# Spreading the first experts' gates in two strips of eight rows, and a newly computed order of steps, in a two-layer decoder on eight cores

## The chip, the cores and the metric

The kernel runs on the 8 cores of one Trainium2 chip. Each core takes 16 of the 128 sequences, so the cores do the same work on different data and exchange nothing. The time is that of the device in microseconds (us), for the slowest core. A core has TensorE (PE in the profile, its weight loads as PEld), VectorE (DVE), ScalarE (ACT), GpSimd (POOL) and SyncE (SP), which here only issues DMAs.

## The reference, cut to what matters

Two decoder layers, each of self-attention, cross-attention and a mixture of experts, each followed by a residual sum and a layer norm, on x of 128 x 64 x 128. The change touches the experts of the first layer:

```python
logits = cos_scores + route_scores                      # (b, s, 8)
gates = _top_k_softmax(logits, TOP_K)                   # two of eight are not zero
h = gelu(einsum('bsd,edh->bseh', x, w1) + b1)           # 8 experts x 64 hidden units
expert_out = einsum('bseh,ehd->bsed', h, w2) + b2
out = einsum('bse,bsed->bsd', gates, expert_out)
```

The kernel multiplies the 512 hidden units of a token by the gate of their expert ahead of the product with `w2`.

## The kernel before, in words

**Tiles and stages.** A core's 1,024 tokens are 8 tiles (t = 0 to 7) of 128 tokens. Each passes six stages: a0 (self-attention), g0 (cross-attention that gathers keys and values at computed places), f0 (experts), a1, a2 (attentions) and f1 (experts). Ahead of the tiles stand steps named p_ and r (positions) and w_ (weights prepared once).

**What sets the order.** A step is one function on one engine: `f0_gb` of tile 3, for example. `schedule()` plays all steps through in Python before the kernel is built. It holds a price in ns for each (`COST`: how long the engine is taken, and after how long the result is there), delays between engines, the eight PSUM banks, and a rank: `LEAD` times the tile number, plus `DEFER` of the step, minus the priced chain of work behind it. At each point the step that can start soonest goes first, and the rank decides between equals. The result is one fixed list per engine. Each engine works through its list in order and stands still where a step's inputs are not there, whatever comes behind.

**Banks.** A step on TensorE takes one bank ("M") or an even bank and the next one ("S") until its reader is done (`READ_BY`).

**The gates of f0.** `f0_gates` (DVE, L1695) makes 128 tokens x 8 gates. `f0_gT` (PE, L1096) turns them to 8 x 128, `f0_gTc` (ACT, L1370) copies them into `gates_cols`, the other 120 rows of which POOL has set to zero (L1913). `f0_gb` (PE, L1104) multiplies by `expert_rows`, which has 8 rows of its own and 120 of zeros: four matmuls of 128 rows, one for each 128 of the 512 hidden units, all to one bank. `f0_gated` (DVE, L1701) multiplies the hidden units by that bank.

**The loads on SP.** Once the positions are done, SP loads what the later stages need: `w_load` 0 is the spread matrix, 1 to 7 are seven slices of pack 3 (weights of f0 and a1), 8 to 12 five slices of pack 4 (weights of a2 and f1). Each waits until the one before has landed. Between them in the same list stands `g0_table` of a tile (L723): four DMAs that copy the keys and values of that tile into a table, after waiting for `g0_low` (DVE, L1589). Who uses the packs first: `w_down` (PE, L995) waits for all of pack 3; `w_bias` (ACT, L1221, which writes a2_bqm, shown as a_bqm in the trace) and `w_bx` 1 (POOL, L1794) wait for all of pack 4.

## Time and profile before

| | us |
|---|---|
| median of 3 runs (lowest to highest) | 343.96 (342.69 to 344.93) |
| the profiled execution | 342.87 |
| its span, slowest core (fastest core) | 340.6 (335.2) |
| PE busy | 293.5 |
| DVE busy | 265.1 |
| ACT busy | 239.4 |
| POOL busy | 201.1 |

The span is the time from the first to the last instruction of a core; some 2.3 us lie around it. TensorE is busiest over the whole span, but the share is a mean over stretches with different limits, so that the engines have to be read stretch by stretch. PEclk is the clock that TensorE was granted, as a share of 2.4 GHz: 0.50 is 1.2 GHz.

### The profile page before, as it was taken

How to read it: one execution, taken by the hardware profiler on the slowest of the kernel's cores; microseconds unless marked ns; L12 is line 12 of the kernel's file. 1: busy time of each engine (PE TensorE's matmuls, PEld its weight loads, DVE VectorE, ACT ScalarE, POOL GpSimd, SP SyncE). 2: the span in 40 equal slices, each digit the busy share in tenths (PEclk: the TensorE clock that was granted, in tenths of full speed). 3: DMA queues.
4: the chain of work that ended last, by engine and by line, in shares of the span. 5: the costliest groups of instructions: out<-in, count | busy, mean ns of one | idle time of the engine just before them, and what ended most of it. 6: DMA issues, size and time to landing. Idle time of an engine off the chain costs nothing.

```text
span 340.6 us, 13524 instructions; the slowest of 8 cores (335.2 to 340.6 us)
## 1 busy us (share of the span) xinstructions
PE 293.5 (86%) x5247; PEld 235.4 (69%) x5247; DVE 265.1 (78%) x783; ACT 239.4 (70%) x626; POOL 201.1 (59%) x423
## 2 busy tenths in 40 slices
PE   2999999997977898877997998998999998887681
PEld 1687667785867787776886886987779766654330
DVE  1466369796848494878699988789999999899994
ACT  2055678885788995989998798877998766554221
POOL 1940039986634819376757464778575476798532
PEclk9999999998599996989999999899999999997956
DMA  6500023331101010010101001000000000000000
GB/s 143 150 4 4 4 76 98 76 93 44 48 23 30 4 34 19 3 51 2 48 5 48 5 4 49 3 2 3 2 2 2 3 3 10 9 0 11 0 23 15
DMA packets 12694, 9.78 MB, mean 29 GB/s; under 512 B 1337, under 2 KB 12297, under 8 KB 12634
## 3 DMA queue, kind: packets, MB, share of 16 engines
q1 hardware_dynamic: 12634, 8.94, 10.0%
q8 instruction: 43, 0.70, 0.9%
q14 instruction: 17, 0.14, 0.1%
HBM read 5.29 MB, written 0.52 MB: 17 GB/s over the span
## 4 chain that ended last, share of the span: by engine, by line
PE 46%; DVE 29%; issue 10%; DMA 5%; ACT 5%; SPq 2%; POOL 2%; POOLq 0%; ACTq 0%; DVEq 0%
PE banks L1071 10%; PE banks L812 5%; PE banks L1056 5%; DVE rmax L1518 3%; PE banks L928 2%; DVE stat L1541 2%; SPq L723 2%; DMA pack<-in_pack 2%; PE banks L955 2%; PE banks L938 2%; ACT arena L1329 2%; PE banks L905 2%; PE banks L1132 2%; DVE hbuf L1551 2%; PE banks L1113 2%
## 5 line engine op out<-in xcount | busy, mean ns | idle before, releaser
L1329 ACT ACTIVATE arena<-banks 128x512 bf16<-128x512 f32 x80 | 45.0, 608 | 6.9 <-PE banks L1056 4.5
L1071 PE MATMUL banks<-arena 128*64 128x64 bf16 x1920 | 38.2, 199 | 5.9 <-issue 4.9
L1071 PEld LDWEIGHTS banks<-arena 128*64 128x64 bf16 x1920 | 35.2, 114 | 9.7 <-issue 8.1
L1872 POOL TENSOR_TENSOR slab<-slab,rmax 128x256 f32<-128x256 f32 x64 | 37.4, 614 | 7.0 <-DVE rmax L1518 7.0
L1860 POOL TENSOR_SCALAR rstd<-mv 128x1 f32<-128x1 f32 x56 | 12.4, 221 | 46.6 <-DVE mv L1542 44.6
L1861 POOL TENSOR_TENSOR rstd<-rstd,mhalf 128x1 f32<-128x1 f32 x56 | 31.6, 564 | 4.7
L1884 POOL TENSOR_TENSOR arena<-slab,hbuf 128x320 f32<-128x320 f32 x32 | 26.4, 858 | 11.9 <-ACT slab L1340 7.7
L1896 POOL TENSOR_TENSOR arena<-slab,mix 128x320 f32<-128x320 f32 x32 | 23.5, 774 | 16.2 <-DVE mix L1667 16.2
L1276 ACT ACTIVATE x<-hbuf,mv,rstd 128x128 f32<-128x128 f32 x48 | 23.7, 502 | 13.1 <-POOL mv L1865 12.8
L1340 ACT COPY slab<-banks 128x320 f32<-128x320 f32 x64 | 26.6, 434 | 7.8 <-PE banks L1071 6.8
L1056 PE MATMUL banks<-arena,spread 81*128 81x128 f16 x320 | 27.1, 232 | 2.7 <-ACT arena L1329 0.9
L955 PE MATMUL banks<-v,slab 128*64 128x36 f32 (+2 forms) x640 | 23.6, 227 | 2.8 <-issue 1.6
L1056 PEld LDWEIGHTS banks<-arena,spread 81*128 81x128 f16 x320 | 22.0, 105 | 5.9 <-issue 4.8
L955 PEld LDWEIGHTS banks<-v,slab 128*64 128x64 f32 x640 | 21.0, 138 | 6.7 <-issue 4.3
L1272 ACT COPY slab<-banks 128x512 f32<-128x512 f32 x40 | 22.7, 594 | 4.0 <-PE banks L938 3.8
L928 PE MATMUL banks<-slab 64*64 64x256 f32 (+1 forms) x384 | 22.9, 355 | 2.0 <-DVE slab L1526 1.2
L938 PE MATMUL banks<-pack,slab 128*128 128x128 f32 x160 | 23.7, 288 | 1.1 <-ACT slab L1266 0.6
L1266 ACT ACTIVATE slab<-slab 128x1024 f32<-128x1024 f32 (+1 forms) x24 | 22.1, 923 | 3.4 <-POOL slab L1872 2.5
L938 PEld LDWEIGHTS banks<-pack,slab 128*128 128x128 f32 x160 | 18.7, 147 | 4.0 <-issue 2.7
L1855 POOL TENSOR_TENSOR slab<-slab,half 128x256 f32<-128x256 f32 x8 | 4.9, 612 | 25.0 <-ACT slab L1189 22.5
L1518 DVE TENSOR_REDUCE rmax<-slab 128x16 f32<-128x1024 f32 x16 | 19.1, 1206 | 0.0
L1132 PE MATMUL banks<-pack,xT 128*128 128x512 f32 x32 | 18.8, 724 | 0.0
(247 smaller groups left out, 802.7 us busy)
## 6 DMA issues: line engine op xcount, KB each, us to landing
pack<-in_pack SPq DMA_DIRECT2D x10, 200.0 KB, 2.5
arena<-arena SPq DMA_DIRECT2D x16, 96.0 KB
arena<-arena SPq DMA_DIRECT2D x16, 94.5 KB
pack<-in_pack SPq DMA_DIRECT2D x1, 568.5 KB, 6.5
x<-in_x SPq DMA_DIRECT2D x2, 256.0 KB, 4.2
slab<-in_ctx SPq DMA_DIRECT2D x1, 512.0 KB, 7.5
out<-x SPq DMA_DIRECT2D x8, 64.0 KB, 1.5
pack<-in_pack SPq DMA_DIRECT2D x1, 464.5 KB, 5.4
```

The costliest lines, as they stand in the source:

```text
L928: mm = pe.matmul(ps[r, at:at + (P if l == "a1" else 256)], *pe_in, start=(l != "a0"), stop=(l != "a0" or c == 1))
L938: mm = pe.transpose(ps[:, i * P:(i + 1) * P], probs[t][:, n * P:(n + 1) * P], ident)
L955: mm = pe.matmul(ps[b * S:(b + 1) * S, n * PV_PAIRS[l] * w:n * PV_PAIRS[l] * w + wide], probsT[t][:, turned, b * S:(b + 1) * S], v[:, at:a ...
L1056: mm = pe.matmul(ps[:, i * P:(i + 1) * P], spread_w[:, n * P:(n + 1) * P], idxT[t][:, half, :], start=True, stop=True)
L1071: mm = pe.matmul(ps[b * S:(b + 1) * S, k * 64:(k + 1) * 64], onehot[t][:, n % 4 * NK + k, b * S:(b + 1) * S], rhs, start=(part == 0), stop ...
L1132: mm = pe.matmul(ps[:, at], xT[t], W["f1_w"][:, at], start=True, stop=True)
L1329: act.activation(onehot[t][:, at:at + 4, :].rearrange("p n q -> p (n q)"), ps, ACT.Relu).then_inc(did[f"g0_hot{u}"], 1)
L1340: act.copy(samp[t][:, n * 20:(n + 1) * 20, :].rearrange("p n w -> p (n w)"), ps[:, 0:NK * 64]).then_inc(did[f"g0_samc{n}"], 1)
L1518: dve.tensor_reduce(rmax[t], probs[t].rearrange("p (h r) -> p h r", r=S), AX, ALU.max).then_inc(did[f"{l}_max"], 1)
L1861: ins = pool.tensor_tensor(rstd[t][:, 1:2], rstd[t][:, 0:1], mhalf[:, :], ALU.pow)
L1872: ins = pool.tensor_tensor(by_head[:, at], by_head[:, at], spread(rmax[t][:, at], 2, S), ALU.subtract)
L1884: ins = pool.tensor_tensor(dst[:, n, :, h, :], kin[:, n, :, h, 0:D8], spread(by_query[:, n, h, :], 2, 2 * NK), ALU.mult)
```

## The change

It spreads the gates with 8 rows instead of 128. The gates are written twice (columns 0 to 7 and 64 to 71 of `small`), turned in one go to rows 0 to 7 and 64 to 71, and a second copy of `expert_rows` is loaded to rows 64 to 71 by one more DMA behind the last slice of pack 3. The four matmuls run in two strips of rows, each strip to a bank of its own, so that `f0_gb` takes a pair of banks. POOL's memset is gone, and with it a wait of ACT. The planner gets new prices for all steps, new `DEFER` values and an offset for each stage and tile (`NUDGE`), and so all lists are new; the steps on each engine stay the same in number. Of the tables, a few rows stand for the rest.

```diff
-    ("f0_gT", PE, ["f0_gates"], "M f0_gT"), ("f0_gTc", ACTE, ["f0_gT"]), ("f0_gb", PE, ["f0_gTc"], "M f0_gb"),
+    ("f0_gT", PE, ["f0_gates"], "M f0_gT"), ("f0_gTc", ACTE, ["f0_gT"]), ("f0_gb", PE, ["f0_gTc"], "S f0_gb"),
...
-    "f0_lg": (175, 293), "f0_h": (987, 1109), "f0_gT": (163, 273), "f0_gb": (968, 1057), "f0_o": (1117, 1280),
+    "f0_lg": (196, 328), "f0_h": (974, 1057), "f0_gT": (162, 270), "f0_gb": (440, 560), "f0_o": (1189, 1333),
-    "f0_rstd": (1170, 1228), "a1_rstd": (1300, 1240), "a2_xb": (351, 409), "a2_rstd": (1179, 1228),
-    "f1_rank": (600, 690), "f1_rstd": (1199, 1223), "g0_table": (300, 2800), "out": (100, 1600), "a1_qc": (264, 372),
+    "f0_rstd": (1200, 1235), "a1_rstd": (1200, 1235), "a2_xb": (351, 410), "a2_rstd": (1193, 1228),
+    "f1_rank": (649, 820), "f1_rstd": (1295, 1235), "g0_table": (3000, 5000), "out": (600, 2200), "a1_qc": (250, 372),
-    "w_load": (150, 2500),
+    "w_load": (650, 3000),
...
+def nudge(step):
+
+    return NUDGE.get(step[0].split("_")[0], (0,) * TILES)[step[1]]
...
-    rank = {k: (LEAD * k[1] if k[0] in by_tile else 0) + DEFER.get(k[0], 0) - chain(k) for k in steps}
+    rank = {k: (LEAD * k[1] + nudge(k) if k[0] in by_tile else 0) + DEFER.get(k[0], 0) - chain(k) for k in steps}
...
-LEAD = 4050
+LEAD = 3995
+NUDGE = {
+    "a0": (-6772, 14963, -280, 5167, 11964, 228, -1782, -1294),
+    "g0": (3495, -3802, -8105, -6165, -7561, -742, -8643, 2506),
+    "f0": (-6487, 1943, -7119, 2293, 364, 4985, 8397, 5267),
+    "a1": (5390, -4793, -166, 353, -1201, -5198, -6631, 3942),
+    "a2": (5369, 1789, 10695, 7880, 8916, 12035, 11748, 11703),
+    "f1": (2124, 5233, 16808, 2971, 18096, -13816, -4481, 16291),
+}
 FIRST = {"r": 2500}
...
-    "w_zero": -1083, "w_half": 8080, "w_bias": 9883, "w_table": 28086, "c_xT": 30000, "c_xTc": -4386, "rt": -30000,
+    "w_up": 5224, "w_upc": -2259, "w_bx": 30000, "w_bv": -5120, "w_bvc": 18974, "w_bo": -30000, "w_boc": 4749,
+    "w_load": 26408, "w_zero": -24838, "w_half": -10054, "w_bias": -9671, "w_table": 30000, "c_xT": 29141,
...
-        small = per_tile(sb("small", [P, TILES, NS]))
+        small_all = sb("small", [P, TILES * NS + 2 * S - NS])
+        small = [small_all[:, t * NS:(t + 1) * NS] for t in range(TILES)]
...
+        gates_twice = [small_all[:, t * NS:t * NS + 2 * S].rearrange("p (a n) -> p a n", a=2)[:, :, 0:E] for t in range(TILES)]
...
-                eng.wait_ge(pack_loaded[n], 16 * max(1, sum(load[0] == n for load in LATE_LOADS)))
+                eng.wait_ge(pack_loaded[n], 16 * (max(1, sum(load[0] == n for load in LATE_LOADS)) + (n == 3)))
...
-                            sp.wait_ge(pack_loaded[before], 16 * sum(load[0] == before for load in LATE_LOADS[:n]))
+                            sp.wait_ge(pack_loaded[before], 16 * (sum(load[0] == before for load in LATE_LOADS[:n]) + (n - 1 == LAST_LOAD[3])))
...
+                    if n == LAST_LOAD[3]:
+                        at = sum(width for _, _, width in PACKS[3][:[name for name, _, _ in PACKS[3]].index("expert_rows")])
+                        sp.dma_start(packs[3][S:S + E, at:at + 4 * P], A["pack3"][0:E, at:at + 4 * P]).then_inc(pack_loaded[3], 16)
...
-                    pe.transpose(ps[0:E, 0:P], gates[t], ident).then_inc(full, 1)
+                    n = S + E if l == "f0" else E
+                    pe.transpose(ps[0:n, 0:P], small[t][:, 0:n], ident).then_inc(full, 1)
 
                 def spread_gates(t):
 
+                    weights(pe, 3)
                     pe.wait_ge(*done("f0_gTc", t))
-                    pe.wait_ge(*emptied("f0_gb", t))
+                    for half in range(2):
+                        pe.wait_ge(*emptied("f0_gb", t, half))
                     ps, full = slot("f0_gb", t), filled("f0_gb", t)[0]
-                    for c in range(4):
-                        mm = pe.matmul(ps[:, c * P:(c + 1) * P], whole["expert_rows"][:, c * P:(c + 1) * P], gates_cols[t],
-                                       start=True, stop=True)
+                    for c in range(2):
+                        for strip in range(2):
+                            rows = slice(S * strip, S * strip + E)
+                            of = 2 * strip + c
+                            mm = pe.matmul(ps[:, strip * UNITS + c * P:strip * UNITS + (c + 1) * P],
+                                           whole["expert_rows"][rows, of * P:(of + 1) * P], gates_cols[t][rows, :], start=True, stop=True)
                     mm.then_inc(full, 1)
...
-                    pe.matmul(ps[:, 0:D], gates_cols[t], whole["f0_b2"], start=False, stop=True).then_inc(full, 1)
+                    pe.matmul(ps[:, 0:D], gates_cols[t][0:E, :], W["f0_b2"], start=False, stop=True).then_inc(full, 1)
...
-                    if l == "f0":
-                        act.wait_ge(*done("f0_rnorm", t))
-                    act.copy((gates_cols[t] if l == "f0" else latT[t])[0:E, :], ps[0:E, 0:P]).then_inc(did[f"{l}_gTc"], 1)
+                    n = S + E if l == "f0" else E
+                    act.copy((gates_cols[t] if l == "f0" else latT[t])[0:n, :], ps[0:n, 0:P]).then_inc(did[f"{l}_gTc"], 1)
...
-                    dve.tensor_scalar(gates[t], lg[:, 40:48], lg[:, 49:50], None, ALU.mult).then_inc(did["f0_gates"], 1)
+                    dve.tensor_scalar(gates_twice[t], spread(lg[:, 40:48], 1, 2), lg[:, 57:58], None, ALU.mult).then_inc(did["f0_gates"], 1)
...
-                    dve.tensor_tensor(hT[t], hT[t], ps, ALU.mult).then_inc(did["f0_gated"], 1)
+                    by_strip = lambda a: a.rearrange("p (s n) -> p s n", s=2)
+                    dve.tensor_tensor(by_strip(hT[t]), by_strip(hT[t]), by_strip(ps)[:, :, 0:2 * P], ALU.mult).then_inc(did["f0_gated"], 1)
...
-                    pool.memset(gates_cols[t], 0.0)
```

What moves, at the places that the prediction speaks of. First SP's list, where the loads meet the tables (L715 and now L729 are slices of packs 3 and 4, L723 and L740 the four DMAs of one tile's table). Before:

```order
L715 DMA pack3<-in_pack3 128x400 x6
L715 DMA pack3<-in_pack3 128x356
L715 DMA pack4<-in_pack4 128x400 x2
L723 DMA arena<-arena 64x3x256
L723 DMA arena<-arena 63x3x256
L723 DMA arena<-arena 64x3x256
L723 DMA arena<-arena 63x3x256
L715 DMA pack4<-in_pack4 128x400 x2
L715 DMA pack4<-in_pack4 128x338
```

Now:

```order
L729 DMA pack3<-in_pack3 128x400 x6
L740 DMA arena<-arena 64x3x256
L740 DMA arena<-arena 63x3x256
L740 DMA arena<-arena 64x3x256
L740 DMA arena<-arena 63x3x256
L729 DMA pack3<-in_pack3 128x356
L732 DMA pack3<-in_pack3 8x512
L729 DMA pack4<-in_pack4 128x400
...
L729 DMA pack4<-in_pack4 128x400 x3
L729 DMA pack4<-in_pack4 128x338
```

The table of tile 0 stands ahead of the last slice of pack 3, and the four DMAs left out ahead of the last four slices of pack 4 are the table of tile 1. L732 is the new DMA.

Second, ACT's list around `w_bias`, the first user of pack 4. Before:

```order
L1295 COPY pack3<-banks 128x512
L1276 ACTIVATE x<-hbuf,mv,rstd 128x128
L1210 COPY cT<-banks 128x128
L1221 ACTIVATE a2_bqm<-half2,pack4 128x2
L1320 ACTIVATE arena<-arena,mhalf 128x80
L1321 ACTIVATE arena<-arena,mhalf 128x80
```

Now, at the same place and further down (row 109 of the list, against row 46 before):

```order
L1318 COPY pack3<-banks 128x512
L1295 COPY slab<-banks 128x512
L1238 COPY xT<-banks 128x128
L1295 COPY slab<-banks 128x512
L1233 COPY cT<-banks 128x128
L1343 ACTIVATE arena<-arena,mhalf 128x80
...
L1368 ACTIVATE small<-small 128x80
L1244 ACTIVATE a2_bqm<-half2,pack4 128x2
```

`w_bias` (L1221, now L1244) has left the place ahead of the g0 work of tile 0 (L1320, now L1343) and stands behind the exponentials of tile 1 in g0 (L1368).

Third, PE's list around `w_down` (L995, now L1012), the first user of pack 3. Before:

```order
L905 MATMUL banks<-pack1,xT 64x64 x4
L928 MATMUL banks<-slab 64x256 x8
L974 MATMUL banks<-pack1,mix 128x128
L995 MATMUL banks<-pack0,pack3 64x128
L928 MATMUL banks<-slab 64x256 x8
L938 MATMUL banks<-pack0,slab 128x128 x16
```

Now:

```order
L955 MATMUL banks<-pack0,slab 128x128 x8
L945 MATMUL banks<-slab 64x256 x8
L955 MATMUL banks<-pack0,slab 128x128 x8
L945 MATMUL banks<-slab 64x256 x8
L871 MATMUL banks<-pack0,x 128x128
L1012 MATMUL banks<-pack0,pack3 64x128
```

`w_down` stands eight steps later: behind two more products of scores (L928, now L945), four more steps of transposed probabilities (L938, now L955), the first transpose of g0 (L854, now L871) and some small ones. On DVE, `g0_low` of tile 0 (L1589), for which the first table waits, has three steps fewer ahead of it: `a0_lift` 5 (L1510), `a0_inner` 0 (L1556 and L1559) and `a0_add` 1 (L1551). ACT's list has 15 table loads against 13.

## Rows read from the trace of the kernel before

**Rows 1.** Spans and granted clock of two cores (span, clock)

```profile
core 2: 335.2 us, clock 0.950
core 4: 340.6 us, clock 0.941
```

**Rows 2.** Busy time by stretch, core 4 (from:to, length, each engine's busy us, PEclk, DMA)

```profile
82.00:160.00 78.00, 67.56 (x1596) 58.65 (x1596) 54.65 (x165) 65.83 (x181) 44.87 (x88) 0.87 0.09 23
160.00:320.00 160.00, 145.46 (x2270) 118.16 (x2270) 144.97 (x433) 123.16 (x318) 105.87 (x228) 0.98 0.04 11
```

**Rows 3.** Core 4's timeline of ACT (start, length, what, idle before and its releaser)

```profile
76.75 0.27 ACT L1210 COPY cT<-banks 128x128 f32<-128x128 f32 x1 [0.55 <-PE banks L848]
80.47 0.30 ACT L1221 ACTIVATE a_bqm<-half,pack 128x2 f32<-128x2 f32 x1 [3.46 <-DMA pack<-in_pack]
```

**Rows 4.** Core 4's timeline of PE at the same place

```profile
79.18 0.27 PE L964 MATMUL banks<-pack,mix 128*128 128x128 f32 x1
81.56 0.30 PE L848 MATMUL banks<-pack,slab 128*128 128x128 f32 x1 [2.11 <-ACT xT L1215]
```

**Rows 5.** Busy time and clock of core 4 behind the gap

```profile
82.00:92.00 10.00, 9.58 (x146) 8.27 (x148) 6.84 (x23) 7.73 (x20) 6.71 (x16) 0.50 0.15 41
```

**Rows 6.** Core 4's timeline of SP, the DMA issues

```profile
67.00 0.33 SPq L715 DMA_DIRECT2D pack<-in_pack  x1
69.76 3.29 SPq L723 DMA_DIRECT2D arena<-arena  x4
73.10 0.48 SPq L715 DMA_DIRECT2D pack<-in_pack  x1
75.69 2.83 SPq L715 DMA_DIRECT2D pack<-in_pack  x2
```

**Rows 7.** Four lines on core 4 (ns least/median/most, first and last start)

```profile
L1221 ACT ACTIVATE a_bqm<-half,pack x1: 296/296/296, 80.5 to 80.5; 128x2 f32<-128x2 f32 x1
L1652 DVE TENSOR_REDUCE mix<-arena x8: 1475/1476/1479, 106.2 to 232.1; 128x160 f32<-128x1280 f32 x8
L1104 PE MATMUL banks<-slab,pack x64: 275/275/421, 161.9 to 263.9; 128*128 128x128 f32 x64
L1597 DVE TENSOR_TENSOR slab<-banks,small x5: 1204/1214/1215, 274.8 to 317.3; 128x1024 f32<-128x1024 f32 x5
```

**Rows 8.** The same four lines on core 2, and its clock from 80 to 90

```profile
L1221 ACT ACTIVATE a_bqm<-half,pack x1: 295/295/295, 79.4 to 79.4; 128x2 f32<-128x2 f32 x1
L1652 DVE TENSOR_REDUCE mix<-arena x8: 1474/1477/1479, 102.7 to 226.6; 128x160 f32<-128x1280 f32 x8
L1104 PE MATMUL banks<-slab,pack x64: 275/275/421, 156.5 to 258.4; 128*128 128x128 f32 x64
L1597 DVE TENSOR_TENSOR slab<-banks,small x5: 1206/1214/1215, 269.3 to 311.8; 128x1024 f32<-128x1024 f32 x5
80.00:90.00 10.00, 8.28 (x181) 7.03 (x182) 7.77 (x25) 9.96 (x27) 7.71 (x17) 1.00 0.15 41
```

**Rows 9.** DVE around g0_low of tile 0, core 4

```profile
67.80 0.46 DVE L1556 SCALAR_TENSOR_TENSOR hbuf<-hbuf,mv,pack 128x128 f32<-128x128 f32 x1
69.34 0.39 DVE L1589 TENSOR_TENSOR arena<-banks,arena 128x256 bf16<-128x256 f32 x1
70.78 1.22 DVE L1510 TENSOR_TENSOR slab<-banks,slab 128x1024 f32<-128x1024 f32 x1
```

**Rows 10.** PE around w_down, core 4

```profile
65.79 0.27 PE L995 MATMUL banks<-pack 128*64 128x128 f32 x1
65.99 1.09 PE L928 MATMUL banks<-slab 64*64 64x256 f32 x16
67.02 1.97 PE L938 MATMUL banks<-pack,slab 128*128 128x128 f32 x16
```

**Rows 11.** One f0_gb (L1104) and its follower in four quadrants, core 4

```profile
190.16 1.06 PE L1104 MATMUL banks<-slab,pack 128*128 128x128 f32 x8
191.15 0.67 PE L928 MATMUL banks<-slab 64*64 64x128 f32 x16
191.74 0.44 PE L1071 MATMUL banks<-arena 128*64 128x64 bf16 x16
```

**Rows 12.** Groups of instructions by line, core 4 (busy us, mean ns, idle before)

```profile
L1357 ACT ACT_TABLE_LOAD x6 | 7.7, 1283 | 0.1
L1913 POOL MEMSET slab<- 128x128 f32 x8 | 1.6, 203 | 0.2
```

More of the change, by code:

```diff
@@ L283 @@
 COST = {
-    "p_xT": (879, 1061), "p_qk": (859, 1023), "p_sq": (863, 1037), "p_bias": (239, 399), "p_sk": (1725, 1966),
-    "r": (1929, 2076), "rt": (873, 1037), "a0_s": (1024, 1094), "w_lenT": (214, 283), "a0_v": (361, 452),
-    "w_qT": (202, 273), "a0_pT1": (437, 600), "a0_pT0": (437, 600), "w_cnT": (133, 223), "w_off": (572, 642),
[11 rows of a table removed]
-    "p_sqc": (598, 682), "w_len": (5255, 5340), "r_cb": (1203, 1288), "a0_vc": (610, 554), "w_cn": (1240, 1325),
[6 rows of a table removed]
-    "f1_add": (742, 828), "p_xTc": (476, 586), "p_own": (577, 687), "p_skc": (1033, 1143), "r_ca": (959, 1073),
[13 rows of a table removed]
-    "w_zero": (5304, 5337), "w_css": (515, 557), "w_table": (1439, 1474), "a0_qm": (571, 612), "a0_sub": (2286, 2326),
[5 rows of a table removed]
-    "a2_k": (232, 387), "w_down": (182, 272), "w_downc": (157, 263), "w_up": (1037, 1127), "w_upc": (482, 592),
-    "a0_lift": (1141, 1216), "a0_max": (1126, 1206), "a2_lift": (1130, 1213), "a2_max": (1126, 1207),
-    "a2_sub": (2282, 2325), "f1_y": (1796, 1886), "f1_mix": (1130, 1217), "w_bx": (824, 859), "w_bv": (211, 281),
-    "w_bvc": (159, 266), "w_bo": (232, 387), "w_boc": (194, 281), "f1_sum": (3258, 3277), "f1_mix_all": (2387, 2475),
-    "w_load": (150, 2500),
+    "p_xT": (1024, 1114), "p_qk": (859, 1021), "p_sq": (847, 1106), "p_bias": (303, 505), "p_sk": (1746, 1969),
+    "r": (1911, 2020), "rt": (923, 1037), "a0_s": (1015, 1094), "w_lenT": (213, 283), "a0_v": (281, 452),
+    "w_qT": (202, 272), "a0_pT1": (437, 601), "a0_pT0": (437, 600), "w_cnT": (152, 223), "w_off": (480, 570),
[11 rows of a table added]
+    "p_sqc": (598, 680), "w_len": (3811, 4926), "r_cb": (1203, 1288), "a0_vc": (582, 550), "w_cn": (1015, 1152),
[6 rows of a table added]
+    "f1_add": (738, 823), "p_xTc": (476, 586), "p_own": (578, 688), "p_skc": (1031, 1141), "r_ca": (964, 1074),
[13 rows of a table added]
+    "w_zero": (5293, 5327), "w_css": (526, 561), "w_table": (1385, 1420), "a0_qm": (571, 612), "a0_sub": (2384, 2324),
[5 rows of a table added]
+    "a2_k": (276, 440), "w_down": (202, 272), "w_downc": (148, 258), "w_up": (1037, 1127), "w_upc": (476, 586),
+    "a0_lift": (1130, 1218), "a0_max": (1126, 1209), "a2_lift": (1131, 1214), "a2_max": (1103, 1207),
+    "a2_sub": (2283, 2325), "f1_y": (1723, 1885), "f1_mix": (1208, 1293), "w_bx": (807, 883), "w_bv": (210, 281),
+    "w_bvc": (156, 266), "w_bo": (325, 488), "w_boc": (194, 278), "f1_sum": (3243, 3284), "f1_mix_all": (2387, 2475),
+    "w_load": (650, 3000),
 }
@@ L1681, in route @@
                     ps = slot("f0_lg", t)
-                    link(dve.tensor_scalar(lg[:, 54:55], lg[:, 52:53], 1e12, None, ALU.min))
-                    link(dve.scalar_tensor_tensor(out=ps[:, 16:24], in0=ps[:, 0:E], scalar=lg[:, 54:55], in1=lg[:, E:2 * E],
+                    link(dve.tensor_scalar(lg[:, 62:63], lg[:, 60:61], 1e12, None, ALU.min))
+                    link(dve.scalar_tensor_tensor(out=ps[:, 16:24], in0=ps[:, 0:E], scalar=lg[:, 62:63], in1=lg[:, E:2 * E],
                                                   op0=ALU.mult, op1=ALU.add))
@@ L1692, in route_gates @@
                     link(dve.tensor_tensor(lg[:, 40:48], shifted[t], lg[:, 32:40], ALU.mult))
-                    link(dve.tensor_reduce(lg[:, 48:49], lg[:, 40:48], AX, ALU.add))
-                    link(dve.reciprocal(lg[:, 49:50], lg[:, 48:49]))
-                    dve.tensor_scalar(gates[t], lg[:, 40:48], lg[:, 49:50], None, ALU.mult).then_inc(did["f0_gates"], 1)
+                    link(dve.tensor_reduce(lg[:, 56:57], lg[:, 40:48], AX, ALU.add))
+                    link(dve.reciprocal(lg[:, 57:58], lg[:, 56:57]))
+                    dve.tensor_scalar(gates_twice[t], spread(lg[:, 40:48], 1, 2), lg[:, 57:58], None, ALU.mult).then_inc(did["f0_gates"], 1)
                 def gate_hidden(t):
@@ L1912, in norm_of_x @@
                     pool.wait_ge(*done("g0_rstd", t))
-                    pool.memset(gates_cols[t], 0.0)
-                    size, root = scratch[t][:, 52:53], scratch[t][:, 53:54]
+                    size, root = scratch[t][:, 60:61], scratch[t][:, 61:62]
                     pool.tensor_tensor(root, rstd[t][:, 0:1], rstd[t][:, 1:2], ALU.mult)
```

9 lines of the change are left out of this document (4 added, 5 removed), and 121 rows, old and new, of tables (COST, DEFER).

## The prediction

> **What bounds the kernel now.** I read the cores first. They do the same work, yet core 2 needs 335.2 us and core 4 340.6 [rows 1], and the slowest sets the time. Then the busy time by stretch [rows 2]: from 82 to 160 us DVE is busy 54.65 of 78 us (70%), from 160 to 320 us 144.97 of 160 (91%), and PE 145.46. So there is slack between the engines up to 160, and little behind it.
>
> Four landmarks tell what that means for the end [rows 7, 8]. From the first sum of f0's spread gates (L1104) to the first mixture of f1 (L1597) core 4 takes 274.8 - 161.9 = 112.9 us and core 2 269.3 - 156.5 = 112.8; from the last L1597 to the end 23.3 and 23.4. But from L1221 to the first L1104 core 4 takes 161.9 - 80.5 = 81.4 us and core 2 156.5 - 79.4 = 77.1. The 5.4 us between the cores are all there when the first L1104 starts, and none is won back. **What is lost ahead of 160 us is paid in full at the end**, and so what is won there should be too.
>
> The largest wait in that part is one thing. ACT comes to `w_bias` (L1221) at 77.0 and stands 3.46 us for the last slice of pack 4 [rows 3]. Behind it in ACT's list is the work of g0, and PE, which waits for ACT, stands 2.11 us [rows 4]. Behind that gap PE's granted clock is 0.50, 1.2 GHz, from 82 to 92 us, with PE busy 9.58 of the 10 us [rows 5]. Core 2 has the same gap but keeps 1.00 from 80 to 90, and reaches the first L1652 23.3 us after L1221 against 25.7 on core 4 [rows 7, 8]: 2.4 us are the price of the low clock. The wait itself comes from SP's list: two slices of pack 4 are issued, the last at 67.00; then SP waits for `g0_low` 0, which ends at 69.73 [rows 9], issues four DMAs of the table (3.3 us), and only then the last three slices, from 73.10, 2.6 us apart [rows 6]. The planner of before counted 300 ns of SP for a table; the rows have 3.29 us, about the length of ACT's wait. The new price is 3000.
>
> **The change, part by part.** The sum is made against the profiled execution, 342.87 us. That is 1.1 us under the median of 343.96.
>
> *`w_bias` moves from row 46 to row 109 of ACT's list.* All that stood behind it, the work of g0 on tile 0, no longer waits for pack 4. Pack 4 itself lands later: its last four slices now wait for table 1. `w_bx` 1 on POOL, the other user, stands behind three more of the 2.3 us subtractions. Should pack 4 be later than about 88 us, that wait comes back on POOL. Won: PE's gap, **-2.1 us**; bounds 0 (another input is late at the same place) and 3.5 (the whole of ACT's wait).
>
> *The low clock behind that gap.* Without the gap the ten microseconds at 1.2 GHz should not come: **-2.4 us**. Bounds 0 (PE is left with another gap) and 4.8, half of PE's 9.58 busy us [rows 5]; I take the difference between the cores, since it holds the other engines' slack.
>
> *`w_down` behind the table.* The last slice of pack 3 now stands behind table 0, with one more DMA behind it, and PE waits for both at `w_down`. Before, `w_down` ran at 65.79 [rows 10]. Now PE has first four more steps of transposes (1.97 us, as the four at 67.02), two of scores (2 x 1.03) and small ones for some 1.5 us: it comes there at about 71.3. On the other side `g0_low` 0 has `a0_inner` 0 (67.80 to 69.34, 1.5 us), `a0_lift` 5 (1.22) and a small add (0.7) fewer ahead of it [rows 9], so it ends near 69.7 - 3.4 = 66.3. The table takes SP to 69.6, the slice lands 2.6 later at 72.2, the new DMA, issued 0.5 behind it, at 72.7. That is a wait of 1.4 us, but the steps ahead of `g0_low` on PE have moved forward as well. **+0.7 us**; bounds 0 and 1.4.
>
> *`f0_gb` in two strips.* Eight instructions take 191.15 - 190.16 = 0.99 us. Next to them sixteen of 128 columns in four quadrants of 64 rows take 191.74 - 191.15 = 0.59 [rows 11], four in each. Two strips have four each as well, so I count 0.59 for `f0_gb`: 0.40 saved for each of 8 tiles, 3.2 us of PE. It falls between 161.9 and 263.9 us [rows 7], where DVE is as full as PE [rows 2], so the end sees between 0 and 3.2; I take **-1.0**, nearer to 0, since none of this work leaves DVE.
> The Trainium skill ("TensorEngine Tiling (Array Packing)", Tiling Modes) says that a change of the tiling mode drains TensorE, which speaks against short runs in strips between full-height matmuls. The sixteen quadrant matmuls of rows 11 stand between two kinds of full height, and 0.59 us from start to start holds both changes; taken as a full 275 ns each [rows 7], 16 drains would cost 4.4 us and turn the saving into 1.2 us of loss on PE. By that rule the sum would be 1 to 2 us higher; the trace bears out the 0.59.
>
> *Two banks instead of one* for the time from `f0_gb` to `f0_gated`, *8 more columns* in `f0_gates`, *72 rows instead of 8* in the turn and the copy: 0, since the columns that stream stay the same or few. Hidden by DVE's own work ahead of `f0_gated`; if PE had to wait for the second bank, it would be up to one short DVE step (0.7) a tile. *POOL's memset* (8 x 203 ns, rows 12) goes: 0, POOL is at 66%.
>
> *Two more table loads on ACT*, 1,283 ns each [rows 12]: 2.6 us on an engine that is busy 123 of 160 us. **+1.0**, bounds 0 and 2.6.
>
> *All other moves.* The steps are the same, in another order on every engine. The rows give no sign of a gain or a loss: 0. Bounds: the 5.4 us by which cores differ with one and the same list, either way.
>
> Sum: 342.87 - 2.1 - 2.4 + 0.7 - 1.0 + 1.0 = 339.1. As the median lay 1.1 above the profiled run, the new one lies between 339.1 and 340.2. I say **339.3 us**.
>
> **The rivals.**
> *The gap moves on (same).* The new lists put some other engine still for two microseconds ahead of 160, and PE's clock falls as before. For it: the clock of core 4 averages 0.87 from 82 to 160 [rows 2], more than the one fall at 82 explains, so there are other gaps. Against: this one was the longest wait for a DMA and had a price that was wrong by a factor of ten. Then -2.1 and -2.4 are lost: 339.1 + 4.5 = 343.6.
>
> *Pack 3 is late (slower).* The place is `w_down` on PE. If `g0_low` 0 ends no sooner than before, at 69.7, the table holds SP to 73.1, the slice lands at 75.7 and the new DMA at 76.2. PE, there at 71.3, stands 4.9 us, with all of its list behind it, and the low clock follows for its 2.4: 7.3 us in place of the 4.5 that went. With the full 2.6 of the table loads and nothing from the strips: 342.87 + 7.3 - 4.5 + 2.6 = 348.3. It decides from some 2 us of wait on, the length of today's gap. Against it: three steps fewer ahead of `g0_low`, and slices now priced at 3000 ns against 2.6 us in the trace.
>
> *The lists fill the slack (much faster).* An offset for each stage and tile can feed DVE sooner. DVE idles 23.4 us between 82 and 160 [rows 2]; a quarter of it, 5.8 us, on top of the forecast gives 333.5. For it: that loss is paid in full at the end. Against: the moves are short, and the idle pieces are spread.
>
> **How the numbers follow.** Forecast 0.48, gap moves on 0.20, pack 3 late 0.13, slack filled 0.19. One per cent of 343.96, about what a measurement of this kernel tells from no change, puts the bounds at 340.5 and 347.4. The forecast's own ends (0 or 3.2 for the strips, 0 or 2.6 for the loads, 0 or 1.4 at `w_down`) give 337 to 342, four fifths of it under 340.5. Faster: 0.39 + 0.19 = 0.58. Same: 0.09 + 0.20 = 0.29. Slower: 0.13. The range reaches down into the filled slack and up over the moved gap: 332.5 to 345.5; it leaves out pack 3 late and the ends of the two others.
>
> **What would show it.** ACT has no wait of over 1 us for a pack at L1244, and PE none of 2 us near 80 us. PE's clock is 1.00 from 80 to 92 on most cores. The last mixture of f1 starts near 313 us on the slowest core instead of 317.3, and some 23 us remain behind it, as before. `w_down` (L1012) waits at most 1.4 us. Each group of eight L1127 takes about 0.6 us from start to start; 1.0 would mean that the strips don't overlap. ACT has 15 table loads. I am wrong if a new wait of 2 us stands in PE ahead of 160, or if DVE from 160 on is less full than 91%.

## The result, and the profile after

The change takes 346.93 us (median of 7 runs, 345.41 to 348.30), the kernel before 343.87 in the same job (342.02 to 344.99): a ratio of 1.0101, 95% interval 1.0064 to 1.0138. It is 1% slower, where 339.3 was forecast. The profiled execution took 346.56 us. Ratios and mean clocks here and below go by fast runs alone, since in some executions, of whichever kernel, the cores of one die get a lower clock and take longer.

The cores of the change, as in [rows 1]: span and mean granted TensorE clock.

```profile
core 0: 343.3 us, clock 0.937
core 1: 338.7 us, clock 0.958
...
core 4: 341.6 us, clock 0.948
...
core 7: 344.8 us, clock 0.932
```

Every core is longer than before, the slowest by 4.2 us. The line of busy times of the change (core 7):

```profile
PE 296.4 (86%) x5247; PEld 233.7 (68%) x5247; DVE 268.2 (78%) x783; ACT 242.2 (70%) x628; POOL 200.9 (58%) x415
```

DVE has the same 783 instructions and is busy 3.1 us more than in the page of before. ACT has two more instructions, the table loads.

The waits that the forecast rested on went as it said. ACT in the change (core 7; start, duration, [idle before and what ended it]), where `w_bias` (L1244) now stands:

```profile
118.83 0.27 ACT L1368 ACTIVATE small<-small 128x80 f32<-128x80 f32 x1 [0.57 <-DVE small L1680]
119.00 0.28 ACT L1244 ACTIVATE a_bqm<-half,pack 128x2 f32<-128x2 f32 x1
```

It waits for nothing; before, ACT stood 3.46 us there [rows 3]. PE at `w_down` (L1012), and PE's longest waits from 60 to 100 us (in total, times, longest):

```profile
71.22 0.27 PE L1012 MATMUL banks<-pack 128*64 128x128 f32 x1 [0.16 <-ACT slab L1295]
```
```profile
PE banks L1062 <- DVE arena L1662: 2.2, 2, 1.4
PE banks L1088 <- issue: 0.7, 1, 0.7
```

No wait for a DMA is left, and none of 2 us. The longest single one is 1.4 us. And the end came later all the same. PE's granted clock over the span, in 40 slices of 8.6 us:

```profile
PEclk9999999999898997699589999999999999987975
```

The digits under 8 (core 7) are the stretches from 134 to 144 and from 165 to 175 us, and the end. At the first of them stands a new wait of PE, for the end of `g0_index` on DVE (L1662):

```profile
134.44 0.72 PE L1062 MATMUL banks<-pack,arena 128*81 128x128 f32 x2 [2.10 <-DVE arena L1662]
```

It is on all 8 cores, 1.6 to 2.1 us long and ending between 133 and 136 us, and the clock falls there on all 8, for 6.8 to 10.2 us.

### The profile page after: what moved, and what is told of

It is laid out like the page before. It is cut to its first block, busy times and chain, and to the rows that moved or that the text cites. A ratio compares the mean times of both kernels' runs of the same rounds, so it can differ in the third digit from the quotient of the medians.

```text
span 344.8 us, 13511 instructions; the slowest of 8 cores (338.7 to 344.8 us)
## 1 busy us (share of the span) xinstructions
PE 296.4 (86%) x5247; PEld 233.7 (68%) x5247; DVE 268.2 (78%) x783; ACT 242.2 (70%) x628; POOL 200.9 (58%) x415
## 3 DMA queue, kind: packets, MB, share of 16 engines
q1 hardware_dynamic: 12650, 8.96, 10.2%
## 4 chain that ended last, share of the span: by engine, by line
PE 44%; DVE 34%; ACT 9%; issue 9%; DMA 1%; POOL 1%; SPq 0%; POOLq 0%; ACTq 0%; DVEq 0%
PE banks L1088 6%; PE banks L1073 4%; PE banks L829 4%; PE banks L955 3%; ACT arena L1352 3%; PE banks L972 3%; PE banks L945 2%; PE banks L1155 2%; DVE stat L1563 2%; DVE rmax L1540 2%; DVE slab L1535 2%; PE banks L1106 2%; DVE hbuf L1573 2%; PE banks L991 2%; ACT slab L1363 2%
## 5 line engine op out<-in xcount | busy, mean ns | idle before, releaser
L1352 ACT ACTIVATE arena<-banks 128x512 bf16<-128x512 f32 x80 | 43.8, 615 | 3.5 <-PE banks L1073 3.1
L1088 PE MATMUL banks<-arena 128*64 128x64 bf16 x1920 | 39.3, 200 | 6.1 <-issue 3.5
L1088 PEld LDWEIGHTS banks<-arena 128*64 128x64 bf16 x1920 | 36.2, 116 | 9.8 <-issue 7.5
L1363 ACT COPY slab<-banks 128x320 f32<-128x320 f32 x64 | 25.7, 436 | 6.3 <-PE banks L1088 5.9
L1073 PE MATMUL banks<-arena,spread 81*128 81x128 f16 x320 | 26.3, 233 | 3.1 <-ACT arena L1338 1.1
L955 PE MATMUL banks<-pack,slab 128*128 128x128 f32 x160 | 25.5, 293 | 0.2 <-ACT slab L1289 0.2
L945 PE MATMUL banks<-slab 64*64 64x256 f32 (+1 forms) x384 | 22.6, 352 | 2.5 <-ACT slab L1268 1.0
L955 PEld LDWEIGHTS banks<-pack,slab 128*128 128x128 f32 x160 | 19.5, 151 | 3.7 <-issue 1.9
```

The costliest lines, as they stand in the source:

```text
L945: mm = pe.matmul(ps[r, at:at + (P if l == "a1" else 256)], *pe_in, start=(l != "a0"), stop=(l != "a0" or c == 1))
L955: mm = pe.transpose(ps[:, i * P:(i + 1) * P], probs[t][:, n * P:(n + 1) * P], ident)
L1073: mm = pe.matmul(ps[:, i * P:(i + 1) * P], spread_w[:, n * P:(n + 1) * P], idxT[t][:, half, :], start=True, stop=True)
L1088: mm = pe.matmul(ps[b * S:(b + 1) * S, k * 64:(k + 1) * 64], onehot[t][:, n % 4 * NK + k, b * S:(b + 1) * S], rhs, start=(part == 0), stop ...
L1352: act.activation(onehot[t][:, at:at + 4, :].rearrange("p n q -> p (n q)"), ps, ACT.Relu).then_inc(did[f"g0_hot{u}"], 1)
L1363: act.copy(samp[t][:, n * 20:(n + 1) * 20, :].rearrange("p n w -> p (n w)"), ps[:, 0:NK * 64]).then_inc(did[f"g0_samc{n}"], 1)
```

## The experiments

Every ratio is to the kernel before, run in the same job. The clock is the mean granted clock of all cores over the runs that the ratios go by; DVE busy is the mean over the 8 cores of the profiled execution.

| kernel | ratio (95%) | clock | DVE busy |
|---|---|---|---|
| before | 1 | 0.940 | 264.4 |
| bias_later | 0.9932 (0.9900 to 0.9965) | 0.953 | 265.4 |
| gb_later | 0.9962 (0.9942 to 0.9983) | 0.949 | 265.2 |
| strips_alone | 1.0164 (1.0118 to 1.0211) | 0.931 | 265.2 |
| lists_alone | 1.0032 (1.0005 to 1.0059) | 0.953 | 268.2 |
| gelu_together | 1.0050 (1.0027 to 1.0074) | 0.952 | 268.3 |
| sub_light | 0.9922 (0.9892 to 0.9953) | 0.959 | 262.9 |
| bias_eight | 1.0079 (1.0050 to 1.0109) | 0.952 | 268.1 |
| rows_eight | 1.0270 (1.0223 to 1.0317) | 0.935 | 268.1 |
| full_twice | 1.0174 (1.0142 to 1.0206) | 0.950 | 267.9 |
| the change | 1.0101 (1.0064 to 1.0138) | 0.945 | 268.5 |
| after_again | 1.0104 (1.0057 to 1.0150) | 0.946 | 268.4 |
| strips_64 | 1.0128 (1.0094 to 1.0161) | 0.948 | 268.3 |
| strips_full_bias | 1.0184 (1.0145 to 1.0223) | 0.940 | 268.1 |
| strips_twice | 1.0164 (1.0131 to 1.0197) | 0.940 | 268.8 |
| one_strip | 1.0395 (1.0352 to 1.0438) | 0.927 | 268.4 |
| pool_noise | 1.0617 (1.0573 to 1.0662) | 0.918 | 267.6 |

### The two halves of the change, each alone

lists_alone is the kernel before with the new tables, lists and banks:

```diff
-        mm = pe.matmul(ps[:, strip * UNITS + c * P:...], whole["expert_rows"][rows, of * P:(of + 1) * P], gates_cols[t][rows, :], ...)
+        mm = pe.matmul(ps[:, c * P:(c + 1) * P], whole["expert_rows"][:, c * P:(c + 1) * P], gates_cols[t], ...)
```

> The prices, ranks and offsets of the change, and with them its lists and its banks to the last step, but the gates spread as before: four matmuls of 128 rows into one bank, eight columns in small, the memset on POOL, no second copy of expert_rows. If the lists made the change slow: 347 to 348.5 us (346.9 plus what the strips saved on PE). If the strips did (the pair of banks, the 16 columns, the extra DMA): 341 to 344, like before or under it. By the prediction's own sum it would be 340.3.

strips_alone is the change with the lists of before replayed:

```diff
+            if f"{k[0]}.{k[1]}" != PLAN[engine][len(order[engine])]:
+                continue
```

> The kernel of the change with the lists of before, written out step by step; only the banks are assigned anew, since f0_gb takes a pair. If the lists made the change slow: 342 to 344.5, since nothing else is left. If the strips did: 346 to 348. By the prediction's own sum it would be 342.9. A third way: the pair of banks comes free late in lists that were made for one bank; then PE shows waits ahead of the spread gates (L1127 and up) or of steps that use the other bank, and the time is 345 or more with the strips themselves as short as in the change (0.64 us).

Neither theory alone held. The lists cost 0.3% (1.1 us), the strips 0.7% on top of them and 1.6% in the old lists. That 1.6% is not the price of the strips alone, since the third way of the expectation is part of it. PE at a later group of strips in strips_alone, core 0:

```profile
214.69 0.71 PE L1270 MATMUL banks<-slab,pack 8*128 8x128 f32 x8 [0.99 <-DVE mv L1707]
```

By the code PE waits there for ACT's copy of the gates and for its two banks, so what it gets from DVE is a bank. This wait is 0.4 to 1.0 us, once on each core, and before has none at its later groups. Ahead of the first group PE stands 2.56 us for ACT's copy instead of 1.97.

Since the pair lists_alone and the change has one list, the start of the same DVE instruction can be set against itself. The mean lag of the change over the 8 cores is 0.3 us at 140 and 160 us, 1.75 at 172, 2.15 at 200, and 2.1 from there to the end. So nearly all that the strips cost in this profile is lost at one place, around the first `f0_gb`. PE there on core 7 of the change:

```profile
165.03 1.01 PE L1073 MATMUL banks<-arena,spread 81*128 81x128 f16 x8
165.97 1.22 PE L1127 MATMUL banks<-slab,pack 8*128 8x128 f32 x8
...
168.47 2.05 PE L1136 MATMUL banks<-pack,slab 128*128 128x128 f32 x8
170.45 0.79 PE L1138 MATMUL banks<-pack,slab 8*128 8x128 f32 x2
```

and the same steps on core 7 of lists_alone (L1116 spreads the gates, L1125 and L1127 are `f0_o`, in the change L1136 and L1138):

```profile
162.98 0.61 PE L1068 MATMUL banks<-arena,spread 81*128 81x128 f16 x8
163.42 1.11 PE L1116 MATMUL banks<-slab,pack 128*128 128x128 f32 x8
...
165.41 1.13 PE L1125 MATMUL banks<-pack,slab 128*128 128x128 f32 x8
166.37 0.39 PE L1127 MATMUL banks<-pack,slab 128*128 128x128 f32 x2
166.59 1.06 PE L1101 MATMUL banks<-xT,pack 128*128 128x128 f32 x8
```

The first eight instructions of `f0_o` take 2.05 us instead of 1.13: the change runs them at 1.2 GHz. In the change 5 of 8 cores fall between 163.8 and 168.1 us, in lists_alone 1 of 8, at 163.5 (two more at 158.5 and 159.5). On this core and on core 6 the fall begins 1.3 us before the first strip and lasts 10.2 us; the one of lists_alone begins 1.1 us before its first group and lasts 3.4. So the clock falls in this stretch without strips too, and what the profiles show with them is more falls and longer ones. The three cores of the change that do not fall there are 1, 2 and 4. The lag of 2 and 4 is -0.6 and 1.2 us at 155 us and within 0.2 us of that at 193; core 1 gains 1.6, and it is the one that falls in lists_alone. The five others lose 1.5 to 4.3 us in that stretch. On cores 2 and 4, then, the strips cost nothing and win nothing.

### What of the strips lowers the clock

```diff
 # strips_64: each strip has 64 rows, 56 of them zeros
-                            rows = slice(S * strip, S * strip + E)
+                            rows = slice(S * strip, S * strip + S)
 # strips_twice: each group issued twice
-                    for c in range(2):
+                    for c in (0, 1, 0, 1):
 # one_strip: all four products in rows 0 to 7
-                            rows = slice(S * strip, S * strip + E)
+                            rows = slice(0, E)
 # full_twice: on lists_alone, full height, each group twice
-                    for c in range(4):
+                    for c in (0, 1, 2, 3, 0, 1, 2, 3):
 # rows_eight: on lists_alone, eight rows, one after another
-    whole["expert_rows"][:, c * P:(c + 1) * P], gates_cols[t],
+    W["expert_rows"][:, c * P:(c + 1) * P], gates_cols[t][0:E, :],
```

> The kernel of the change, its lists and its two strips on two banks, but each strip with 64 rows (8 with gates, 56 with zeros in expert_rows) instead of 8, and the last product of f0_o over 128 rows as before; for that the memset on POOL and ACT's wait for it are back. In the change 5 of 8 cores fall to 1.2 GHz for 3.4 to 10.2 us near the first group of strips (163.8 to 168.1 us), with the four-matmul form in the same lists one of 8. If it is the few rows in use that let the clock fall: like lists_alone, 344.5 us or under, with at most 2 cores that fall between 160 and 175 us. If it is the shorter time in which TensorE is busy there, or something else of the strips: 346 to 347.5, 4 to 6 cores. If the falls there are chance: either, and the profile's count does not go with the time.

> The kernel of the change with each group of eight strip matmuls issued twice (the same values to the same banks): some 0.45 us more of TensorE work for each of 8 tiles, 3.6 us in all, in 8-row matmuls. If the clock falls near the first group because TensorE has too little to do there: fewer cores fall than in the change (2 or less) and the time is 344 to 346. If the rows in use matter: the same 5 cores or more, and 347 to 349.5. By the work alone, with no effect of the clock: 347 to 348.

> The kernel of the change, but all four products of the spread gates use rows 0 to 7, so that there is one strip of rows instead of two; both banks, the 16 columns, the turn of 72 rows and all lists stay. If two strips at once are what lowers the clock: 344 to 345, and the mean granted clock over all timed runs back from 0.945 to 0.952 as in lists_alone. If eight rows instead of 128 do it (in f0_gb and in the last product of f0_o), or the pair of banks: 346 to 348 at 0.945.

> lists_alone with each group of four full-height matmuls (two instructions each) issued twice, some 0.9 us more of TensorE work for each of 8 tiles, 7 us in all. It stands against strips_twice, where twice the strips cost 0.6% over the change and the clock fell from 0.945 to 0.940. If strips lower the clock and full-height work does not: the mean clock stays at 0.951 to 0.954, and the time is 345.5 to 348.5 by the work alone. If any added work in that stretch lowers the clock: 0.94 and 348 to 351.

> lists_alone with one thing changed: each of the four products of f0_gb, still one after another into one bank, reads 8 rows of expert_rows and of the gates instead of 128 (120 of them zeros). No strips, no pair of banks in use, no second copy. If few rows in use are what lowers TensorE's clock: like one_strip, a mean clock under 0.94, falls behind the first group in most cores, and 350 us or more. If one_strip was slow for its own sake (the banks, the turn of 72 rows): like lists_alone, 1.003 to before and a clock of 0.952.

> The kernel of the change itself, on the same chip as the two above and against the same runs of before. 1.008 to 1.013 to before, mean clock 0.943 to 0.947. If it comes out at 1.003 with 0.952, what was read as the price of the strips was a difference between chips.

rows_eight shows that the rows count, since one line differs from lists_alone. Products over eight rows, no strips and no second bank, take the mean clock from 0.953 to 0.935 and the time from 1.003 to 1.027. full_twice adds as many full-height products again and keeps 0.950. strips_twice, with eight rows, goes to 0.940. The change from full height to eight rows and back, of which rows_eight has one more a tile, is not the reason: bias_eight, below, has as many and keeps 0.952. one_strip was expected at 344 to 348 and took 355.7 us, a ratio of 1.0395 at a clock of 0.927; it is the change with its eight-row products one after another. The stretch from 160 to 180 us (PE busy, instructions, clock), core 7 of lists_alone and then of rows_eight:

```profile
core 7: us, PE busy (x), PEclk, DMA share, GB/s
...
160.00:180.00 20.00, 18.05 (x414) 1.00 0.12 28
```
```profile
core 7: us, PE busy (x), PEclk, DMA share, GB/s
...
160.00:180.00 20.00, 17.89 (x304) 0.85 0.09 22
```

PE is about as busy in both, but with 304 instructions instead of 414; the clock is what differs. Of the profiled executions, all 8 cores fall between 162 and 169 us in strips_twice and in one_strip (7 to 14 us long), and in rows_eight 5 cores fall again at 204 to 207 us, where lists_alone has no fall at all.

So the expectation of strips_twice (fewer falls, since TensorE has more to do) was wrong, and that of rows in use right in its main point. It is not the whole of it: strips_64 has all 128 rows in use, and against the change its clock (0.948) comes back by a third only, its time not at all; 4 of its cores still fall between 160 and 175 us, the count that its expectation gave to something else of the strips. What that is stays open. after_again puts the change at 1.0104 on the chip of rows_eight, so the 0.7% is no difference between chips.

### The product that the forecast did not cost

The change also cut the last product of `f0_o`, the experts' bias times the gates, from 128 rows to 8.

```diff
 # bias_eight, on lists_alone
-  pe.matmul(ps[:, 0:D], gates_cols[t], whole["f0_b2"], ...)
+  pe.matmul(ps[:, 0:D], gates_cols[t][0:E, :], W["f0_b2"], ...)
 # strips_full_bias: the change with this line as before, the memset and ACT's wait back
```

> lists_alone with only the last product of f0_o (the experts' bias times the gates, one of five) over 8 rows instead of 128, as the change has it. If this small product carries part of the change's loss: 1.005 to 1.010 to before and a mean clock of 0.945 to 0.950. If the loss is the spread gates' alone: like lists_alone, 1.003 and 0.952.

> The kernel of the change with its two strips of eight rows, but the last product of f0_o over 128 rows as before (for that the memset on POOL and ACT's wait for it are back). It differs from strips_64 in the rows of the strips alone. From the traces: f0_o should take 1.22 us from start to start again instead of 1.455 (lists_alone against bias_eight), 1.9 us less of TensorE over 8 tiles, so that the strips' own 0.25 us a tile is kept. If the change's loss is work on TensorE: at or under lists_alone, 1.000 to 1.004 to before. If it is the low clock that the strips bring: the mean clock stays at 0.945 to 0.948 and the time at 1.006 to 1.012.

bias_eight on core 1:

```profile
167.81 1.13 PE L1125 MATMUL banks<-pack,slab 128*128 128x128 f32 x8
168.87 0.48 PE L1127 MATMUL banks<-pack,slab 8*128 8x128 f32 x2
169.28 1.16 PE L1101 MATMUL banks<-xT,pack 128*128 128x128 f32 x8
```

From the start of L1127 to the next step it is 169.28 - 168.87 = 0.41 us, in lists_alone above 166.59 - 166.37 = 0.22. Over the 64 groups of all cores `f0_o` takes 1.454 us instead of 1.218 (medians at full clock). `f0_gb` shows the same: 0.894 us with 128 rows, 1.083 with eight rows one after another, 0.643 in two strips, 1.090 for two groups of strips. A group of strips thus takes 0.45 us, and some 0.2 go into the change from full height to eight rows and back. The Trainium skill ("TensorEngine Tiling (Array Packing)", Tiling Modes) says that a change of the mode drains TensorE; the trace agrees, with 0.19 to 0.24 us for a pair.

The two sizes cancel: 0.25 us won in `f0_gb`, 0.24 lost in `f0_o`, for each tile. The clock of bias_eight is that of lists_alone; its 0.5% more is about the 1.9 us of work, with intervals that just touch. strips_full_bias gives this work back (its `f0_o` takes 1.215 us) and is slower than the change, 1.0184, at a clock of 0.940: five of its cores fall between 201 and 206 us. It differs from strips_64 in the rows of the strips alone: 64 rows instead of eight give a clock of 0.948 instead of 0.940 and a ratio of 1.0128 instead of 1.0184, though the two intervals overlap by 0.0016. Its time was expected at 1.000 to 1.004 or at 1.006 to 1.012, and neither held. So the work on TensorE is not what makes the change slow, and the lower clock goes with the strips. Why the clock falls further with less work is not shown.

### What the new lists cost, and what they win

```diff
 # bias_later, on before: rows moved in the lists
-  ACT:  ... c_xTc.1 w_bias.0 g0_abs.0 ... g0_hi.1 w_bvc.1 g0_hot1.0 ...
+  ACT:  ... c_xTc.1 g0_abs.0 ... a0_x.2 g0_hot2.0 w_bias.0 a0_vc.5 ... g0_hot8.0 w_bvc.1 g0_hot1.1 ...
-  POOL: ... a0_xb.7 w_bx.1 a0_sub.5 a0_rstd.2 a0i_rstd.3 a0_sub.6 ...
+  POOL: ... a0_xb.7 a0_sub.5 a0_rstd.2 a0i_rstd.3 a0_sub.6 w_bx.1 ...
 # gb_later, on bias_later
-  PE:   ... g0_q.5 f0_gb.0 g0_sam5.4 g0_sam7.4 g0_sam4.4 ...
+  PE:   ... g0_q.5 g0_sam5.4 g0_sam7.4 f0_gb.0 g0_sam4.4 ...
 # gelu_together, on lists_alone
-  ACT:  ... a1_exp.2 f0_x.3 f0_gelu.5 a1_x.1 ...
+  ACT:  ... f0_x.3 f0_gelu.5 a1_exp.2 a1_x.1 ...
```

> The kernel before, with only the users of pack 4 moved behind its landing: w_bias and w_bvc 1 on ACT some 20 and 30 rows later, w_bx 1 on POOL behind two more subtractions, w_bv 1, w_bo 1 and w_boc 1 behind them. ACT's wait of 3.46 us and POOL's of 2.3 us at 80 us should be gone, and PE's gap of 2.11 us. If what is lost ahead of 160 us is paid in full at the end, as the prediction says: 339.4 (4.5 less), with the start of the first L1104 at 157.5 instead of 161.9. If the slack ahead of 160 us takes it up, or the low clock comes at another place: 343 to 344.5, and the first L1104 within 1.5 us of before.

> bias_later with one more step moved: f0_gb 0 stood in PE's list where PE waited 1.97 us for ACT's copy of the gates; it goes behind the samples 5 and 7 of tile 4, so that PE works in that gap. If such a gap is worth its length and the fall of the clock behind it: 1 to 2 us less than bias_later, a ratio of 0.988 to 0.991 to before. If DVE's list sets the end there: like bias_later, 0.993.

> lists_alone with one step of ACT moved: a1_exp 2 goes three rows down, behind f0_gelu 5, so that f0_gelu 4 and 5 stand together and ACT loads 13 tables instead of 15, 2.6 us less of ACT. The prediction took 1.0 us for the two loads, bounds 0 and 2.6: 343.5. If they lie beside DVE's own work: 344 to 345, like lists_alone (344.5). If a1_exp 2 is what DVE waits for: over 345.

bias_later is 0.7% faster than before, some 2.3 us, and is the fastest kernel here that does the whole work. (Its lists also have `w_bv` 1, `w_bo` 1 and `w_boc` 1 later, behind `w_bx` 1.) The gap is gone and the fall behind it is shorter and later: in before 7 of 8 cores fall at 80.1 to 83.2 us, most for 10.2 us, in bias_later 6 of 8 at 90.7 to 96.7 us, for 3.4. The stretch of 80 to 92 us on core 4, before and then bias_later:

```profile
80.00:92.00 12.00, 10.02 (x148) 0.58 0.12 34
```
```profile
80.00:92.00 12.00, 10.52 (x222) 1.00 0.22 62
```

But the win shrinks on the way. Against before its DVE instructions start 2.7 us sooner at 100 us (mean of the cores), 0.9 at 120, 1.9 at 220 and 1.4 at the end. The first `f0_gb` starts 1.0 us sooner as a mean of the cores, and on core 4, for which 4.4 were expected, at 161.8 us, where it was. gb_later filled the next gap of PE, of 1.97 us, and won nothing. gelu_together took the two table loads out (2.6 us of ACT) and won nothing either.

Against bias_later, lists_alone is 1.0% slower, 3.4 us, with the same mean clock. DVE's idle time is the same (71.5 and 71.7 us, means of the cores); its busy time is 2.8 us longer for the same instructions. Two lines show where. DVE's L1726 in before and the same line, L1738, in lists_alone (shortest/median/longest ns, core 4):

```profile
L1726 DVE SCALAR_TENSOR_TENSOR mix<-mix,pack x8: 224/225/536, 262.5 to 328.3; 128x64 f32<-128x64 f32 x8
```
```profile
L1738 DVE SCALAR_TENSOR_TENSOR mix<-mix,pack x8: 225/420/784, 262.1 to 328.5; 128x64 f32<-128x64 f32 x8
```

And one instruction of lists_alone on DVE (core 4), with what POOL did at that time, then the same instruction of a later tile, with POOL at rest:

```profile
111.94 0.86 DVE L1679 TENSOR_TENSOR mix<-arena,small 128x160 f32<-128x160 f32 x1
```
```profile
111.69 1.83 POOL L1896 TENSOR_TENSOR arena<-slab,hbuf 128x320 f32<-128x320 f32 x2 [7.41 <-ACT slab L1352]
```
```profile
144.74 0.33 DVE L1679 TENSOR_TENSOR mix<-arena,small 128x160 f32<-128x160 f32 x1
```

Taking the shortest instance of each line as its length alone, the surplus on instructions that have POOL at work for at least half their time is 18.0 us in before, 18.5 in bias_later, 20.7 in lists_alone and in the change (means of the cores; 489, 498, 511 and 505 instructions). All others together have 2. So 2.2 of the 2.8 us between bias_later and lists_alone lie beside POOL. Two runs test that it is POOL's work:

```diff
 # pool_noise, on before, behind the norms
+                    if step[:2] in ("f0", "a1", "a2"):
+                        for _ in range(4):
+                            link(pool.tensor_tensor(noise[:, :], noise[:, :], noise[:, :], ALU.mult))
 # sub_light, on lists_alone
+                        at = slice(at.start, at.start + 1)
                         ins = pool.tensor_tensor(by_head[:, at], by_head[:, at], spread(rmax[t][:, at], 2, S), ALU.subtract)
```

> The kernel before with work added on POOL that nobody waits for: behind each of the 32 norms of f0, a1, a2 and f1 POOL multiplies a spare 128 x 112 block by itself four times. If work on POOL makes the instructions of DVE beside it longer (in the traces so far 18.0 us of DVE's time in before and 20.7 in lists_alone are such lengthening, on 489 and 511 instructions): DVE's busy time rises from 263.9 us (mean of the cores) by 2 to 8 us, though its instructions are the same, and the time by 2 to 8 us. If the two do not touch: DVE's busy time stays within 0.5 us, and the time rises only by what POOL's chain is delayed, 0 to 3 us.

> lists_alone with three quarters of one POOL work left out: each of the 64 subtractions of the row maximum covers one head of four, 64 columns instead of 256, so the probabilities of the other heads are not the reference's; some 25 us less on POOL. If POOL beside DVE makes DVE's instructions longer: DVE's busy time, the mean of the cores, falls from 268.2 us to 262 to 265.5, and the excess beside that line from 5.6 us to under 2.5. If it does not: 267 us or more. The time: pool_noise paid 20.9 us for 36 us added behind 24 norms; if POOL's own length is on the path as much here, 10 us less or more (under 335); if it is only DVE's lengthening, 340 to 342.

(pool_noise adds the work behind 24 norms, those of f0, a1 and a2, not 32.) sub_light is the clear one; it leaves out three quarters of each subtraction, so that its result is not the reference's. With 20 us less of POOL (202.7 to 182.7 in the busy lines) the same DVE instructions take 5.3 us less and their surplus beside POOL falls from 20.7 to 15.0:

```profile
PE 291.4 (86%) x5247; PEld 231.6 (69%) x5247; DVE 262.8 (78%) x783; ACT 240.3 (71%) x628; POOL 182.7 (54%) x423
```

The time falls by 1.1%, 3.8 us, and DVE's idle time stays (71.7 and 71.6 us). Its clock is also higher, 0.959, so that not all of the 3.8 us need be DVE's. pool_noise raised DVE's busy time by 3.2 us (264.4 to 267.6), within what was expected, and the time by 21 us, which was not: in the profile four fifths of what the mean core loses is new idle time of DVE (73.8 to 89.6 us, of 18.9). It was meant as work that nobody waits for, but it stands in POOL's list ahead of steps that others do wait for.

The Trainium skill ("SBUF — State Buffer", Who interferes with whom) says that a DVE instruction with two inputs in SBUF contends with a GpSimd instruction that reads SBUF, over a pair of ports that works as an exclusive lock. The trace agrees: 0.86 us beside POOL's product, 0.33 alone.

## Why the prediction was wrong

By its own steps:

- **PE's gap and the low clock behind it, -4.5.** The mechanism was right and the size was off: bias_later wins 2.3 us. In its trace 2.7 us were won at 100 us, not 4.5, and on 6 of 8 cores the fall came back some 10 us later at a third of its length. And the premise that what is won ahead of 160 us is won in full at the end failed: those 2.7 us were 0.9 at 120 and 1.4 at the end. The two cores on which it rested [rows 7, 8] had a difference that arose over the whole of 80 to 160 us, and nothing in them said that a difference at 90 us reaches 160.
- **`w_down`, +0.7.** PE came at 71.2 us (71.3 forecast) and waited 0.16 us: the term was 0.2. "Pack 3 late" did not happen.
- **The strips, -1.0.** This step has the wrong sign. The group takes 0.643 us, near the 0.59 counted, but full height takes 0.894 in the same lists, so that 0.25 were won and not 0.40. The 8-row product in `f0_o` was in the diff and had no term; it costs 0.24. What remained is a loss of 0.7%, 2.4 us, with a mean clock of 0.945 instead of 0.953. The forecast left the clock out here, though it had read it as the price of a gap. By the slope below (1.85 us for each 0.01 in the change) the clock is some 1.5 of the 2.4.
- **The Trainium skill's rule on drains** ("TensorEngine Tiling (Array Packing)", Tiling Modes), which the forecast set aside since the quadrants of [rows 11] held both changes in 0.59 us, was right in what it warned of: the pair costs 0.2 us, and there were two pairs a tile, not one.
- **Two table loads, +1.0.** 0: gelu_together, 1.0050, against 1.0032.
- **All other moves, 0 with bounds of 5.4.** It was +3.4 us (lists_alone against bias_later), inside the bounds and the largest loss of all, put at nothing since the rows gave no sign. DVE's busy time was read as fixed for a fixed set of instructions. It is not: it rose by 2.8 us, 2.2 of them on instructions beside POOL. That POOL lengthens them is shown by sub_light; that this is what the 3.4 us are is read from the busy times, and no run reorders them back to test it.

From before to bias_later, to lists_alone, to the change it is -2.3 + 3.4 + 2.4 = +3.5 us, the ratio of 1.0101. This sum closes by the way it is made, and the 0.2 us at `w_down` and the table loads are inside the 3.4. The -2.3 is what the moved wait wins in the old lists; what it wins in the new ones was not measured by itself.

Of the signs named in advance, ACT's wait at L1244, PE's near 80 us, `w_down` and the strips' 0.6 us all came as for the forecast, and the time did not. The clock from 80 to 92 us did not stay at 1.00 on most cores: 7 of 8 fell once between 81.2 and 91.8, though for a third as long as core 4 of before. Both signs of being wrong showed: the new wait of PE ahead of 160 us, at 134 us, 2.1 us on three of the cores, and DVE of core 7, which from 160 to 320 us is busy 139.89 us, 87%. The last mixture of f1 (L1619) starts at 326.3 us instead of 317.3, with 18.5 us behind it instead of 23; f1's order had changed, so that this landmark no longer measured what it had.

The rival "pack 3 late" had the right side (slower) for a wrong reason, and "the gap moves on" (343.6) was part of the truth: the wait and the fall at 134 us are what it described. lists_alone has both too (1.9 to 2.1 us, falls between 132 and 136), so they come with the lists; its mean clock is 0.953 all the same, and no run prices this wait by itself.

## What to carry to other kernels

In a stretch where TensorE's clock already falls on some cores, cutting a product to the rows that are not zero is no free saving: each turn from full height to eight rows and back costs some 0.2 us here, and eight rows lowered the clock where 128 rows of mostly zeros kept it. When a list is reordered, count what comes to lie beside POOL, since the busy time of DVE moved with it here, and test a single moved wait first: here moving six steps won 0.7%, and computing all lists anew gave that back and more.
